# A graph layer's last turn: settled nodes are normalised early, x is loaded again and added on TensorE, and the last relation product comes out transposed

## The edit

The nodes are laid out anew for the end: 3,000 nodes as 24 blocks of 125, and the last 125 nodes as a block of their own. x is loaded a second time in that layout. ScalarE takes the mean off it, in 25 instructions where VectorE had one. In the last turn TensorE writes x to three banks of PSUM by a product with the identity, and adds the 24 blocks of `outT` to it by f32 products with the identity in place of transposes; this is done ahead of the last group's aggregation, since the last turn's edges belong to the last 125 nodes alone (where a list of edges differs, the general branch, which is there before too, does the work). The three parts are normalised and stored there. The last turn's relation product is split by group: the first group's is made and transposed as before, 64 columns wide; the second group's is made with weights and data exchanged, so that it needs no transpose. The last group's aggregates are copied by bank. The final stage handles one block.

```diff
-    YCUT = (0, 8, 16, 21, NB)
+    YCUT = (0, 8, 16, 24, NB)
     YT = len(YCUT) - 1
+    EARLY = YT - 1
+    EB = YCUT[EARLY]
+    SETTLED = EB * NP
...
         def y_bank(n):
 
-            bank = (own[0], own[1], own[2], rel)[n]
+            bank = own[n % 3]
             k = YCUT[n + 1] - YCUT[n]
             return bank[0:NP, 0:k * D].rearrange("p (b d) -> p b d", d=D)
...
-            group_loop(sp, turn, first=2)
+            group_loop(sp, turn, first=2, last=LAST)
+            sp.wait_ge(rest_done, 2)
+            for p0, p1 in PARTS:
+                sp.dma_start(x_sb[p0:p1, 0:EB, :], x[0:SETTLED, :].rearrange("(p b) d -> p b d", b=EB)[p0:p1, :, :]).then_inc(x_again, 16)
+                sp.dma_start(x_sb[p0:p1, EB, :], x[SETTLED + p0:SETTLED + p1, :]).then_inc(x_again, 16)
+            turn(LAST, False)
+            ov = out[0:SETTLED, :].rearrange("(p b) d -> p b d", b=EB)
+
+            def store(n, done):
+                b0, b1 = YCUT[n], YCUT[n + 1]
+                for p0, p1 in PARTS:
+                    if b1 <= EB:
+                        sp.dma_start(ov[p0:p1, b0:b1, :], y[p0:p1, b0:b1, :]).then_inc(done, 16)
+                    else:
+                        sp.dma_start(out[SETTLED + p0:SETTLED + p1, :], y[p0:p1, EB, :]).then_inc(done, 16)
+
+            for n in range(EARLY):
+                sp.wait_ge(y_ready, n + 1)
+                store(n, out_done)
             with go_general(sp):
                 sp.dma_start(g_w[:, :, :], weight.rearrange("r k d -> k r d")).then_inc(g_w_in, 16)
...
+                for n in range(EARLY):
+                    sp.wait_ge(g_y_ready, n + 1)
+                    store(n, g_out_done)
+                sp.wait_ge(g_out_done, 32 * EARLY)
+            for n in range(EARLY, YT):
                 sp.wait_ge(y_ready, n + 1)
-                for p0, p1 in PARTS:
-                    sp.dma_start(out.rearrange("(p b) d -> p b d", b=NB)[p0:p1, b0:b1, :], y[p0:p1, b0:b1, :]).then_inc(out_done, 16)
+                store(n, out_done)
             sp.wait_ge(out_done, 32 * YT)
...
+            pool.memset(least[:, :], float(SETTLED)).then_inc(least_set, 1)
+            pool.wait_ge(least_set, 1)
+            pool.affine_select(out=least[:, :], in_=least[:, :], compare_op=ALU.is_ge, fill=-1.0,
+                               base=-2 * LAST, pattern=[[0, 1]], channel_multiplier=1).then_inc(least_set, 1)
...
+            def take_last():
+
+                for h in range(2):
+                    if h == 0:
+                        act.wait_ge(bank_done, 1)
+                        act.wait_ge(rel_ready, LAST)
+                    else:
+                        act.wait_ge(agg_ready[1], LAST + 1)
+                    for q in range(2):
+                        last = act.activation(aggT[q * D:(q + 1) * D, :, 1, h * SPAN:(h + 1) * SPAN],
+                                              agg[1][q * D:(q + 1) * D, h, :].rearrange("d (n r two) -> d r n two", r=RQ, two=2)[:, :, :, q],
+                                              ACT.Copy)
+                        if h == 1:
+                            last.then_inc(agg_copied[1], 1)
+                act.wait_ge(agg_copied[1], LAST * 3 + 3)
+                clear_agg(1)
+
+            def take_rel_first():
+
+                act.wait_ge(rel_ready, LAST + 1)
+                act.wait_ge(relT_ready, LAST)
+                act.activation(rel_rows[0:2 * SPAN, :], rel[0:2 * SPAN, 0:D], ACT.Copy).then_inc(rel_taken, 1)
...
+            def center_x():
+
+                act.wait_ge(x_mean_done, 2)
+                for b in range(NB):
+                    last = act.activation(x_sb[:, b, :], x_sb[:, b, :], ACT.Identity, bias=x_mean[:, b:b + 1])
+                last.then_inc(x_centered, 1)
+
+            def square(n, ready, done):
+                b0, b1 = YCUT[n], YCUT[n + 1]
+                act.wait_ge(ready[0], ready[1])
+                act.activation(sq[:, b0:b1, :], y_bank(n), ACT.Square).then_inc(done, 1)
+
+            def root(n, ready, done):
+                b0, b1 = YCUT[n], YCUT[n + 1]
+                act.wait_ge(ready[0], ready[1])
+                act.activation(std[:, b0:b1], var[:, b0:b1], ACT.Sqrt).then_inc(done, 1)
...
             def turn(i, odd, more=True):
                 if more and not is_first(i):
                     narrow_sources(i + 1, 0, not odd)
                 if not is_first(i):
                     take_agg(i - 1, 1)
+                if not more:
+                    center_x()
...
             turn(LAST, False, more=False)
-            take_agg(LAST, 1)
-            take_rel(LAST)
+            act.activation(std[:, 0:1], one[:, :], ACT.Sqrt).then_inc(table_loaded, 1)
+            act.wait_ge(table_loaded, 1)
+            for n in range(EARLY):
+                square(n, (y_done, n + 1), sq_done)
+                if n >= 1:
+                    root(n - 1, (var_done, n), std_done)
+            root(EARLY - 1, (var_done, EARLY), std_done)
+            take_rel_first()
+            take_last()
...
-            act.activation(std[:, 0:1], one[:, :], ACT.Sqrt).then_inc(table_loaded, 1)
-            act.wait_ge(table_loaded, 1)
-
-            for n in range(YT + 1):
-                if n < YT:
-                    b0, b1 = YCUT[n], YCUT[n + 1]
-                    act.wait_ge(y_done, n + 1)
-                    act.activation(sq[:, b0:b1, :], y_bank(n), ACT.Square).then_inc(sq_done, 1)
-                if n >= 1:
-                    b0, b1 = YCUT[n - 1], YCUT[n]
-                    act.wait_ge(var_done, n)
-                    act.activation(std[:, b0:b1], var[:, b0:b1], ACT.Sqrt).then_inc(std_done, 1)
...
+            for n in range(EARLY, YT):
+                square(n, (y_done, n + 1), sq_done)
+                root(n, (var_done, n + 1), std_done)
...
-            step(v.tensor_scalar(far[:, :], reach[:, :], float(WIN), FAR, ALU.is_ge, ALU.mult))
+            step(v.tensor_scalar(far[:, 0:GT], reach[:, :], float(WIN), FAR, ALU.is_ge, ALU.mult))
+            dve.wait_ge(least_set, 2)
+            step(v.tensor_scalar(far[:, GT:GT + 2], base[:, :], least[:, 0:1], FAR, ALU.is_lt, ALU.mult))
             settle()
...
-            def add_rel(i):
+            def add_rel(i, more=True):
 
                 at = [a for u in range(2) for a in half_starts(i, u)]
                 dve.wait_ge(relT_ready, i + 1)
@@ -618,7 +696,11 @@
                     if not (is_first(i) and h == 0):
                         dve.wait_ge(rel_added, i * 4 + h)
                     o = outT[:, bass.ds(at[h], SPAN)]
-                    v.tensor_tensor(o, o, rel[0:D, D + h * SPAN:D + (h + 1) * SPAN], ALU.add).then_inc(rel_added, 1)
+                    r = rel[0:D, D + h * SPAN:D + (h + 1) * SPAN]
+                    if h >= 2 and not more:
+                        r = agg[0][0:D, 0, (h - 2) * SPAN:(h - 1) * SPAN]
+                        dve.wait_ge(last_ready, 1)
+                    v.tensor_tensor(o, o, r, ALU.add).then_inc(rel_added, 1)
...
-            def add_x():
-
-                ov = outT[:, 0:N].rearrange("d (p b) -> d b p", b=NB)
-                dve.wait_ge(rel_added, 4 * LAST)
-                for n in range(XT):
-                    b0, k = n * XB, min(XB, NB - n * XB)
-                    dve.wait_ge(xT_done, n + 1)
-                    o = ov[:, b0:b0 + k, :]
-                    v.tensor_tensor(o, o, own[n % 3][0:D, 0:k * NP].rearrange("d (b p) -> d b p", p=NP), ALU.add).then_inc(xT_taken, 1)
-                dve.wait_ge(xT_taken, XT)
+            def mean_x():
+
+                dve.wait_ge(x_again, 64)
+                v.tensor_reduce(x_mean[:, :], x_sb[:, :, :], AX.X, ALU.add).then_inc(x_mean_done, 1)
+                dve.wait_ge(x_mean_done, 1)
+                v.tensor_scalar(x_mean[:, :], x_mean[:, :], -1.0 / D, None, ALU.mult).then_inc(x_mean_done, 1)
+
+            def variance(n, ready, summed, done):
+                b0, b1 = YCUT[n], YCUT[n + 1]
+                dve.wait_ge(ready, n + 1)
+                v.tensor_reduce(sqsum[:, b0:b1], sq[:, b0:b1, :], AX.X, ALU.add).then_inc(summed, 1)
+                dve.wait_ge(summed, n + 1)
+                v.tensor_scalar(var[:, b0:b1], sqsum[:, b0:b1], 1.0 / D, EPS, ALU.mult, ALU.add).then_inc(done, 1)
+
+            def finish(n, ready, inverted, done):
+                b0, b1 = YCUT[n], YCUT[n + 1]
+                dve.wait_ge(ready, n + 1)
+                v.reciprocal(rstd[:, b0:b1], std[:, b0:b1]).then_inc(inverted, 1)
+                dve.wait_ge(inverted, n + 1)
+                v.tensor_tensor(y[:, b0:b1, :], y_bank(n),
+                                rstd[:, b0:b1].rearrange("p (b o) -> p b o", o=1).to_broadcast([NP, b1 - b0, D]),
+                                ALU.mult).then_inc(done, 1)
...
                 else:
-                    dve.wait_ge(again_done[0], 1)
-                    dve.wait_ge(again_done[1], 1)
-                    take_mean(x_sb, x_mean, x_centered, NB)
+                    mean_x()
...
-                    add_x()
```

(166 more changed lines are left out.)

## What the kernel has to compute

```python
h = feat[src]
m = zeros
for r in range(16):
    m = m + where(etypes == r, 1.0, 0.0)[:, None] * (h @ weight[r])
out = segment_sum(m, dst, num_segments=3125)
y = x + out
return (y - mean(y)) / sqrt(var(y) + 1e-5)      # over the 64 features, eps 1e-5
```

## Where the time went without the edit

| | before |
|---|---|
| device time, median of 3 | 769.73 us (769.6 to 770.04) |
| device time of the profiled execution | 767.57 us |
| its span | 765.7 us |
| TensorE busy | 688.7 us (90%) |
| VectorE busy | 655.6 us (86%) |
| ScalarE busy | 627.9 us (82%) |
| GpSimd busy | 553.0 us (72%) |
| granted TensorE clock, 700 to 736 us | 1.00 of full |
| the same, 742 to 748 us | 0.50 of full |

### One profiled run, no edit

The page is one execution under the profiler, slowest core; times in us unless marked ns, Lnnn a source line. Parts: engine busy times, 40 slices in busy tenths (PEclk is TensorE's granted clock), DMA queues, the critical chain, the costliest instruction groups (busy, mean ns, idle before and its releaser), DMA issues.

```text
span 765.7 us, 25286 instructions
## 1 busy us (share of the span) xinstructions
PE 688.7 (90%) x8746; PEld 667.9 (87%) x8747; DVE 655.6 (86%) x2201; ACT 627.9 (82%) x1217; POOL 553.0 (72%) x591
## 2 busy tenths in 40 slices
PE   1779999999999999989999999999999899899955
PEld 1579999999999999989898998999989899899955
DVE  4997898989899898989989889798989889799825
ACT  5668988989898898988889897898988889788713
POOL 2777777777777777777777777777777777777760
PEclk9979999999999999999999999999999999999976
DMA  8423223222222222222222222222222223222111
GB/s 204 94 66 85 74 75 83 79 65 82 79 69 78 79 78 69 79 72 76 79 73 74 79 78 69 79 66 81 79 65 82 79 65 82 73 72 69 52 50 43
DMA packets 29901, 58.93 MB, mean 77 GB/s; under 512 B 11656, under 2 KB 11906, under 8 KB 29882
## 3 DMA queue, kind: packets, MB, share of 16 engines
q0 software_dynamic: 18464, 37.85, 18.0%
q1 hardware_dynamic: 11110, 20.02, 9.4%
q10 hardware_dynamic: 308, 0.80, 0.5%
HBM read 56.23 MB, written 2.40 MB: 77 GB/s over the span
## 4 chain that ended last, share of the span: by engine, by line
PE 55%; POOL 17%; issue 10%; ACT 7%; DMA 5%; DVE 5%; ACTq 1%; POOLq 0%; DVEq 0%
PE own L766 43%; POOL rows L338 16%; PE agg L804 8%; DMA rows<-x_parts,gidx 4%; ACT pick L429 4%; PE rel L817 3%; DVE pick L537 2%; ACT away L423 1%; DMA x_sb<-in_x 1%; POOL rows L334 1%; ACT rows L439 1%; PE own L914 1%; DVE outT L646 0%; ACT rows L438 0%; ACT gidx L382 0%
## 5 line engine op out<-in xcount | busy, mean ns | idle before, releaser
L338 POOL DMA_INDIRECT rows<-x_parts,gidx x558 | 529.4, 949 | 182.4 <-issue 163.3
L766 PE MATMUL own<-xp,pick 125*128 125x192 bf16 x5725 | 493.0, 248 | 24.1 <-ACT pick L429 11.2
L766 PEld LDWEIGHTS own<-xp,pick 125*128 125x128 bf16 x5725 | 475.2, 99 | 38.1 <-issue 32.0
L537 DVE TENSOR_SCALAR pick<-src_h,node 125x516 bf16<-125x516 f16 (+1 forms) x1220 | 459.4, 456 | 35.3 <-ACT src_h L390 35.3
L423 ACT ACTIVATE away<-src_h,node_neg 125x516 bf16<-125x516 f16 (+1 forms) x305 | 192.5, 693 | 9.1 <-PE own L766 7.5
L429 ACT ACTIVATE pick<-away,one 125x516 bf16<-125x516 bf16 (+1 forms) x305 | 192.1, 697 | 0.0
L804 PE MATMUL agg<-onehot,rows 128*128 128x112 bf16 x2418 | 136.1, 215 | 34.3 <-DMA rows<-x_parts,gidx 25.0
L804 PEld LDWEIGHTS agg<-onehot,rows 128*128 128x128 bf16 x2418 | 126.1, 100 | 40.0 <-issue 37.9
L604 DVE TENSOR_SCALAR onehot<-ramp,krel 128x112 bf16<-128x112 bf16 x806 | 148.9, 261 | 0.0
L438 ACT ACTIVATE rows<-own 128x384 bf16<-128x384 f32 x122 | 57.3, 469 | 80.1 <-PE own L766 79.8
L402 ACT ACTIVATE aggT<-agg 64x512 f32<-64x512 f32 x124 | 72.8, 588 | 19.0 <-PE agg L804 17.4
(11 more groups left out here) (67 smaller groups left out, 86.0 us busy)
## 6 DMA issues: line engine op xcount, KB each, us to landing
src_b<-in_src SPq DMA_DIRECT2D x61, 258.0 KB
rows<-x_parts,gidx POOLq DMA_INDIRECT x577, 2.4
x_parts<-xp SPq DMA_DIRECT2D x1, 728.0 KB
x_parts<-xp SPq DMA_DIRECT2D x1, 672.0 KB
out<-x_sb SPq DMA_DIRECT2D x2, 224.0 KB
x_sb<-in_x ACTq DMA_DIRECT2D x1, 364.0 KB
x_sb<-in_x ACTq DMA_DIRECT2D x1, 336.0 KB
src_i<-in_src SPq DMA_DIRECT2D x1, 312.0 KB
```

The source lines that it names most:

```text
L338: pool.indirect_dma_start(rows[:, u, j, :], None, x_parts, bass.IndirectOffsetOnAxis(ap=gidx[:, u, j:j + 1], axis=0)).then_inc(rows_in[u] ...
L537: v.tensor_scalar(pick[u][:, b, 0:CUT * cut_width(u, odd)], src_h[u][:, :, 0:cut_width(u, odd)], node[:, b:b + 1], None, ALU.is_equal).the ...
L766: return nc.tensor.matmul(own_slot(u, h), pick[u][:, b, h * P:(h + 1) * P], xp[:, b, 0:SPLIT, :].rearrange("p s d -> p (s d)"), start=(b = ...
```

## Forecast, written ahead of the run

The end was taken as bound by a serial chain after the last gathered row: 10 us saved there, the aggregation some 3.5 us late, net 7 us, giving 762.7 us, between 759 and 767.

## Timing with the edit

The edit hardly moved the run time (-0.22%).

| | before | after |
|---|---|---|
| device time, median of 31 runs each | 769.24 us (768.09 to 770.27) | 767.47 us (765.28 to 769.53) |
| device time of the profiled execution | 767.57 us | 768.54 us |
| its span | 765.7 us | 766.7 us |
| last aggregation ends | 746.7 us | 757.7 us |
| from there to the end of the span | 19.0 us | 9.0 us |

The ratio is 0.9978, with a 95% interval of 0.9971 to 0.9985: 1.8 us faster. The two profiled executions show a difference of +1.0 us instead; that of before is faster than all its 31 runs and that of after slower than its median, so the profile is read here for where the time went and the runs for how much.

A forecast was written before the change was run, and what follows sets the result against it.

The forecast's parts named there:

- 8 us for the messages: On TensorE ahead of the last aggregation: 24 blocks, two f32 instructions each at about 0.17 us, 8 us in all.
- the way to the messages: Before the messages: x and ScalarE's centring push the transposed product from 733.9 to about 736.5 us, VectorE's adds to 738.
- the tail: Behind the last aggregation: copies 0.8, products 1.9, adds 0.7, identity products 0.8, normalisation 1.7, store 2.7; 8.6 us.
- the predicted 750: End of the last aggregation, after messages, first group's product and aggregation: near 750 us, some 3.5 us late.
- a net gain of 7 us: Whole kernel: 10 us saved at the end, less the aggregation ending some 3.5 us late; net 7 us.
- The strongest way to the other side: TensorE's new work at half clock: messages 12 us, first product 3.7, aggregation 3.8; end 2 to 3 us later, about 772.

## Afterwards

### Why the prediction was right in direction and wrong in size

**The main cause.** The change did shorten the end: from the last aggregation's end to the end of the span it took 9.0 us in place of 19.0. But the work that it moved ahead of that aggregation stands in TensorE's own queue: x, the first group's product and above all the messages, the products that add the settled blocks of `outT` to x. It made the aggregation end 11.0 us later, at 757.7 in place of 746.7 us. That is why 1.8 us is left of the gain (767.47 against 769.24 us, ratio 0.9978). With 21 of the 24 settled blocks' messages left out, 42 of their 48 instructions (two for each block), and nothing else changed, the last aggregation ended at 747.0 us and the kernel took 756.12 us, 12.0 under the kernel before beside it (768.08): the gain was there, and the messages ate some 10 us of it. The end behind the aggregation stayed at 9.1 us there: TensorE's jump past the general branch, told below, was short, but the settled parts' normalisation on VectorE became the limit.

**The step that failed: 8 us for the messages.** The prediction priced the 48 instructions of the messages at 0.17 us each, "between" a full-clock and a half-clock transpose. They took 12.09 us, 0.25 each. The number had stood in the profile before: 21 transposes of an operand with nearly the same stride (25 elements) in 5.16 us are 0.246 each. The prediction had read a faster rate from counts in short stretches of the kernel before, where an instruction that overlaps a bound is counted on both sides:

```profile
754.50:755.00 0.50, 0.50 (x4) 0.50 (x4) 1.00 0.00 0
...
756.50:757.50 1.00, 1.00 (x6) 1.00 (x6) 0.50 0.00 0
```

The starts of these transposes in the trace are 0.233 us apart before and after the granted clock fell from 1.00 to 0.50 among them. The messages kept their rate too: 10 in 2.30 us at 2.4 GHz granted, 36 in 8.80 us at 1.2 GHz, an overlapping one counted in both stretches. With 125 nodes side by side as the stationary operand the same 48 instructions took 8.04 us, 0.11 each at the full clock and 0.21 at half, and the kernel 763.22 us, 4.9 under the kernel before beside it (768.08). The weight load of every 24th f32 element set the pace.

The Trainium skill, "SBUF — State Buffer", section "Door 1: The DMA port swizzle", says that SBUF, the on-chip memory that holds the operands, is read in lines of 16 bytes and that an access which crosses to a new line each time pays for it; every 24th f32 element is 96 bytes apart, and the trace agrees: 0.25 us against 0.11. The Trainium skill, "TensorE: Matmul & The Clock Gate", section "LDWEIGHTS (loading the stationary operand)", gives a load as its columns over 1.2 in nanoseconds, which for 125 columns is an estimate of 0.10 us; the products with nodes side by side agree at 0.11 us at the full clock, but not at half of it, 0.21 us, and the strided ones don't at either.

**The second miss: the way to the messages.** They were expected to start at 738 and started at 740.7 us. Some 0.6 us of this was there before x: the relation product ahead of it began at 729.61 in place of 728.99 us. ScalarE's centring took 6.07 us, TensorE waited 1.32 us for the copies behind it, and x then took 4.50 us, for the most part at half a clock (0.61 on average from 732.85 to 737.2 us), so that the transposed product of the turn before, expected at 736.5, was done at 739.4. With x centred by one VectorE instruction the wait was gone, x took 2.79 us at the full clock and the kernel 763.87 us, 4.2 under the kernel before beside it (768.08). A wait does not always bring the half clock: of four profiled executions with this wait of 1.3 us, three had x at half a clock for the most part (4.5 us) and one, with TensorE's general branch left out, at the full clock (2.81 us). How often the kernel after has it at half is open.

**The third: the tail came out right by errors that cancel.** Predicted 8.6 us behind the last aggregation, measured 9.0. The last product, with 64 columns of weights at the full clock, took 1.13 us and not 1.9, and the one block's normalisation and store took 3.5 us and not 4.4. But TensorE's jump past a general branch whose code it does not run took 3.08 us, from 759.2 to 762.3, which the prediction did not have. So the final block's first product began only at 762.44, 1.96 us behind VectorE's last add (760.48). In the kernel before the same jump took 0.34 us and was over at 751.9, ahead of VectorE's adds. With that branch left out of TensorE's program the gap was gone and the kernel took 764.39 us, 3.7 under the kernel before beside it (768.08) where the change alone gave 1.8. The Trainium skill, "Runtime: NRT & Kernel Launch", section "Instruction fetch mechanics", says that a taken branch whose target isn't among the loaded pages stalls until the page is fetched. The traces fit it: an instruction transfer lies inside the jump in the three programs where it took 3.1 to 3.4 us, and none where it took 0.34 us; that the fetch is the cause is not shown by a run of its own.

**The sum, mended.** Start of the messages +2.7, messages +4.1, last aggregation 3.0 in place of 2.1: the aggregation ends 7.7 us later than the predicted 750, and the tail 0.4 us more: that turns a net gain of 7 us into a loss of 1.0 us in the two profiled executions, and into a gain of 1.8 us in the medians. The first group's product took the 1.9 us that it was given, but by luck: it ran at half the clock, and with 64 columns in place of 128; the last product, as wide, took 1.13 us at the full clock.

**The strongest way to the other side** had the messages at 12 us by the half clock. It named the right term and almost the right number, and the wrong cause. It also added up wrong: its own terms (738 + 12 + 3.7 + 3.8, and 8.6 behind them) end at 766.1 us, 0.4 us later than the span before and not 2 to 3. The product and the aggregation behind it were not slowed as much as it feared (1.90 and 3.02 us, against 3.7 and 3.8).

### What to carry to other kernels

Work moved into an engine's idle time is free only as long as it ends before what that engine was waiting for. Here TensorE's waits for the last gathered rows in the kernel before, 5.88 and 1.86 us,

```profile
741.95 1.86 PE L804 MATMUL agg<-onehot,rows 128*128 128x112 bf16 x18 [5.88 <-DMA rows<-x_parts,gidx]
745.67 1.02 PE L804 MATMUL agg<-onehot,rows 128*128 128x112 bf16 x9 [1.86 <-DMA rows<-x_parts,gidx]
```

were given 14.0 us of work (messages 12.1, a product 1.9), with x, 4.5 us, ahead of it. Price a product by the operand that is loaded, its stride included, from a row of the same access pattern, and divide busy time by count over a whole row, not over short stretches. A branch has no fixed price: the same jump took 0.34 us in one program and 3.08 us in the next, so look up its own row in each trace.

### What the runs showed of the hardware that was not expected

- An instruction of an f32 product (two for each product) with a stationary operand of 64 x 125 elements at a step of 24 took 0.25 us at granted clocks of 1.00 and 0.50 alike; at a step of 1 it took 0.11 and 0.21.
- The granted clock fell to 0.50 at about 743.1 us and stayed there until about 756.7, though TensorE had been busy without a gap since 740.7, behind a wait of 1.3 us, with the strided products first. With the operand side by side it fell at about 741.3, where TensorE had been busy since 738.75, behind a wait of 1.3 us too.
- The jump past a general branch on TensorE took 3.08 us in the kernel after, and 0.34 us in the kernel before and in a program with 42 product instructions fewer ahead of the branch and 42 fewer inside it.
